# A two-layer graph network: counting edges by base-56 digits, and gathers of k in bursts that wait for landing

## The diff under test

Edges are counted in a table of 56 by 56 (a node's number as two digits of base 56) in place of 25 by 125. The table is stored to memory and loaded back as 25 by 125, and the rounds of the count stand in other places between the products. A burst holds 16 gathers of one column and is issued when the whole burst ahead of it has landed; the pace by dense units is gone.

```diff
-    KG = 11
+    DIGITS = 56
+    KG = 16
-    BURST = 16
-    LEAD = [8, 1]
-    PACE = [5.0, 5.5]
-    def units_before(l, n):
-        if n == 0 or n % BURST:
-            return 0
-        units = LEAD[l] + PACE[l] * (n // BURST)
-        return int(units) if units <= PLAIN else PLAIN + int(2 * (units - PLAIN))
+    COUNTS_AT = 8
+    EDGES_AT = 4
...
+        bursts = [[[st for st in gathered[l] if st % RC == c][i:i + KG] for c in range(RC)
+                   for i in range(0, sum(st % RC == c for st in gathered[l]), KG)] for l in range(2)]
+        def bursts_landed(l, m, g):
+            return sum(len(burst) for i, burst in enumerate(bursts[l][:m]) if i % 2 == g)
...
# TensorE
-                            last = pe.matmul(bank[7][0:NT, 0:TN], hhi[part][:, j, :], hlo[part][:, j, :],
+                            last = pe.matmul(bank[7][0:DIGITS, 0:DIGITS], hhi[part][:, j, :], hlo[part][:, j, :],
...
-                    pe.wait_ge(cnt_ready, 1)
+                    pe.wait_ge(counts_loaded, 16)
                     pe.transpose(bank[7][0:TN, 256:256 + NT], counts, ident[0:NT, 0:NT]).then_inc(sums_done, 1)
...
-                    for n in range(0, WT, 2):
+                    done = 0
+                    for n in range(WT):
                         w_products(n)
-                        w_products(n + 1)
-                        hist(n // 2)
+                        if done < 3 * (n + 1) // 4:
+                            hist(done)
+                            done += 1
...
# ScalarE
+                        if t == COUNTS_AT:
+                            act.wait_ge(cnt_ready, 1)
+                            act.dma_start(node_counts.rearrange("(a b) -> a b", a=DIGITS), digit_counts).then_inc(counts_stored, 16)
+                        if t == COUNTS_AT + 2:
+                            act.wait_ge(counts_stored, 16)
+                            act.dma_start(counts, node_counts[0:N].rearrange("(t p) -> t p", p=TN)).then_inc(counts_loaded, 16)
...
# GpSimd
-                for n, st in enumerate(gathered[l]):
-                    m = n // KG
-                    if n % KG == 0 and m >= 2:
-                        pool.wait_ge(s["k_gathered"][m % 2], 16 * KG * (m // 2))
-                    if units_before(l, n) > 0:
-                        pool.wait_ge(s["dense_done"], 2 * UNITS + units_before(l, n))
-                    nc.gpsimd.indirect_dma_start(
+                for m, burst in enumerate(bursts[l]):
+                    if m >= 1:
+                        pool.wait_ge(s["k_gathered"][(m - 1) % 2], 16 * bursts_landed(l, m, (m - 1) % 2))
+                    for st in burst:
+                        nc.gpsimd.indirect_dma_start(
...
# VectorE: the one-hots of a round, the first 4 rounds ahead of the edge rows and the rest behind them
-                    for one_hot, digit, numbers, size in ((hhi[part], d_hi_16, hi_numbers, NT), (hlo[part], d_lo_16, lo_numbers, TN)):
+                        for one_hot, digit in ((hhi[part], d_hi_16), (hlo[part], d_lo_16)):
```

More of the change, by code:

```diff
@@ L50, in rgat_kernel @@
     assert HCOLS * TN == E and HROUNDS * NT == HCOLS and HROUNDS == R * DC - 1
+    DIGITS = 56
+    assert DIGITS * DIGITS >= N and DIGITS <= TN
     ORDER_P = max(d for d in range(1, TN + 1) if (E - 1) % d == 0)
@@ L56, in rgat_kernel @@
     LOOP = 20
-    KG = 11
-    assert STEPS % LOOP == 0 and LOOP % GS == 0 and LOOP % AHEAD == 0 and LOOP % RC == 0 and STEPS % (2 * KG) == 0
+    KG = 16
+    assert STEPS % LOOP == 0 and LOOP % GS == 0 and LOOP % AHEAD == 0 and LOOP % RC == 0
     U = 5
@@ L123, in rgat_kernel @@
     E_SPOTS = [[205, 207], [194]]
-    def units_before(l, n):
-        if n == 0 or n % BURST:
-            return 0
-        units = LEAD[l] + PACE[l] * (n // BURST)
-        return int(units) if units <= PLAIN else PLAIN + int(2 * (units - PLAIN))
-    assert all(units_before(l, n) <= PLAIN + len(ORDER) - 2 * TURN // 3 for l in range(2) for n in range(STEPS - FOUND[l]))
+    COUNTS_AT = 8
+    EDGES_AT = 4
     assert max(FOUND) <= ROWS and KCOLS * PER[1] <= 512
@@ L145, in rgat_kernel @@
     step_tiles = nc.dram_tensor("step_tiles", (STEPS,), I16, kind="Internal").ap()
+    node_counts = nc.dram_tensor("node_counts", (DIGITS * DIGITS,), F32, kind="Internal").ap()
     cursor = nc.dram_tensor("cursor", (N + P, 1), F32, kind="Internal").ap()
@@ L230, in k_at @@
             return k_edge[:, at * HEADS[l]:(at + 1) * HEADS[l]]
+        bursts = [[[st for st in gathered[l] if st % RC == c][i:i + KG] for c in range(RC)
+                   for i in range(0, sum(st % RC == c for st in gathered[l]), KG)] for l in range(2)]
         def k_landed(l, c, g):
-            return sum(1 for n, st in enumerate(gathered[l]) if st % RC <= c and n // KG % 2 == g)
+            return sum(len(burst) for m, burst in enumerate(bursts[l]) if burst[0] % RC <= c and m % 2 == g)
+        def bursts_landed(l, m, g):
+            return sum(len(burst) for i, burst in enumerate(bursts[l][:m]) if i % 2 == g)
         def k_found_at(l, q):
@@ L341, in rgat_kernel @@
         as_numbers = lambda ap, n: ap.bitcast(BF16)[:, 0:n * HA].rearrange("p (a n) -> p a n", n=n)
[L342 to L345, removed]
+        hlo = [as_numbers(ring[0:TN, i, 0:D], DIGITS) for i in range(3)]
+        hhi = [as_numbers(ring[0:TN, 3, i * 256:(i + 1) * 256], DIGITS) for i in range(3)]
+        digits = ring[0:TN, 4, 64:D].bitcast(BF16)[:, 0:DIGITS]
+        assert HA * DIGITS <= 512
         d_lo_16, d_hi_16 = d_y.bitcast(BF16)[:, 0:HCOLS], d_i.bitcast(BF16)[:, 0:HCOLS]
@@ L350, in rgat_kernel @@
         counts = same[0:NT, 2 * P:2 * P + TN]
+        digit_counts = same[0:DIGITS, 3 * P:3 * P + DIGITS]
         q2_row, k2_row = big[:, MASKS_AT:MASKS_AT + D], big[:, AMAX_AT:AMAX_AT + D]
@@ L445, in rgat_kernel @@
         ends_ready, tiles_stored, tiles_ready = (sem(n) for n in ("ends_ready", "tiles_stored", "tiles_ready"))
+        counts_stored, counts_loaded = sem("counts_stored"), sem("counts_loaded")
         start_ready, cursor_ready, sort_step, sort_moved = (sem(n) for n in
@@ L747, in hist_end @@
                 def hist_end():
-                    pe.matmul(bank[7][0:NT, 0:TN], zero_bf[:, 0:NT], zero_bf[:, 0:TN], start=False, stop=True
+                    pe.matmul(bank[7][0:DIGITS, 0:DIGITS], zero_bf[:, 0:DIGITS], zero_bf[:, 0:DIGITS], start=False, stop=True
                               ).then_inc(counts_done, 1)
                 def turn_counts():
-                    pe.wait_ge(cnt_ready, 1)
+                    pe.wait_ge(counts_loaded, 16)
                     pe.transpose(bank[7][0:TN, 256:256 + NT], counts, ident[0:NT, 0:NT]).then_inc(sums_done, 1)
@@ L764, in _ @@
                     pe.wait_ge(consts_ready, 2)
-                    pe.matmul(bank[7][0:NT, 0:TN], zero_bf[:, 0:NT], zero_bf[:, 0:TN], start=True, stop=False)
+                    pe.matmul(bank[7][0:DIGITS, 0:DIGITS], zero_bf[:, 0:DIGITS], zero_bf[:, 0:DIGITS], start=True, stop=False)
                     pe.wait_ge(qk_loaded, 32)
                     pe.wait_ge(s["qk_copied"], 2)
-                    for n in range(0, WT, 2):
+                    done = 0
+                    for n in range(WT):
                         w_products(n)
-                        w_products(n + 1)
-                        hist(n // 2)
-                        if n % DC == 0 and n > 0:
+                        if done < 3 * (n + 1) // 4:
+                            hist(done)
+                            done += 1
+                        if n % DC == 1 and n > DC:
                             w_turns(n // DC - 1)
-                    hist(WT // 2)
                     w_turns(R - 1)
-                    hist(WT // 2 + 1)
                     pe.wait_ge(s["qk_copied"], 2 + WT)
@@ L784, in flats @@
                                 first_turn(t - 1)
-                    done = WT // 2 + 2
                     rest = HROUNDS - done
@@ L792, in _ @@
                         flats(2 * n, 2 * n + 2)
+                    flats(2 * rest, COUNTS_AT + 5)
                     turn_counts()
-                    flats(2 * rest, 2 * rest + 2)
+                    flats(COUNTS_AT + 5, COUNTS_AT + 6)
                     sum_counts()
-                    flats(2 * rest + 2, NT)
+                    flats(COUNTS_AT + 6, NT)
                     first_turn(NT - 1)
@@ L1035, in _ @@
             act.wait_ge(consts_ready, 1)
-            nc.scalar.copy(hi_numbers, small[0:TN, c_it]).then_inc(numbers_set, 1)
-            nc.scalar.copy(lo_numbers, iota_n[0:TN, :]).then_inc(numbers_set, 1)
+            nc.scalar.copy(digits, iota_n[0:TN, 0:DIGITS]).then_inc(numbers_set, 1)
             act.wait_ge(consts_ready, 2)
@@ L1390, in _ @@
                 pool.wait_ge(lanes_ready, 1)
-                for n, st in enumerate(gathered[l]):
-                    m = n // KG
-                    if n % KG == 0 and m >= 2:
-                        pool.wait_ge(s["k_gathered"][m % 2], 16 * KG * (m // 2))
```

(31 more changed lines are left out.)

## The computation

```python
def rgat_conv(x, W, q, k, b, src, dst, etype, heads, ...):
    xr = einsum('nd,rdf->rnf', x, W)           # three dense products a node
    oi, oj = xr[etype, dst], xr[etype, src]
    alpha = leaky_relu(oi @ q + oj @ k, 0.2)   # one number an edge and head
    e = exp(alpha - segment_max(alpha, dst)[dst])
    a = e / (segment_sum(e, dst)[dst] + 1e-16)
    return segment_sum(a * oj, dst) + b
h   = elu(rgat_conv(x, W1, q1, k1, b1, ...))   # 4 heads
out = layernorm(x + rgat_conv(h, W2, q2, k2, b2, ...))   # 1 head
```

## Baseline

| | |
|---|---|
| median of 3 runs | 2863.11 us (2859.1 to 2863.45) |
| the profiled execution's own time | 2836.65 us, span 2835.0 us |
| TensorE (PE) busy | 2565.2 us (90%) |
| GpSimd (POOL) busy | 1614.9 us (57%) |
| VectorE (DVE) busy | 1374.2 us (48%) |
| gathers of k (L1397) | 700, 689.7 us busy, 985 ns each |
| chain that ended last | 82% TensorE, 7% issue, 4% unknown queue, 3% VectorE |

### Profiler output for the unedited kernel

One profiled execution on the slowest core, in us unless ns is written; L12 is line 12 of the kernel. 1 busy time (PEld: TensorE's weight loads), 2 busy tenths in 40 slices (PEclk: granted clock), 3 DMA queues, 4 the chain that ended last, 5 costly groups with the idle time before them and its releaser, 6 DMA issues.

```text
span 2835.0 us, 42701 instructions
## 1 busy us (share of the span) xinstructions
PE 2565.2 (90%) x10313; PEld 1688.0 (60%) x10313; DVE 1374.2 (48%) x2633; ACT 1034.5 (36%) x2986; POOL 1614.9 (57%) x1671
## 2 busy tenths in 40 slices
PE   7998889888989999999998999999998999999997
PEld 3754545555568888888886556566554444444444
DVE  8546454453567777777779133333232222222222
ACT  1110000000048787887876210000002445444444
POOL 1367565555456566666663676666613666666664
PEclk9999999999999999999999999999998999999999
DMA  8541333322268888888883222222226998998886
GB/s 287 145 128 39 83 79 80 86 74 59 67 193 270 261 261 265 267 264 262 264 254 117 65 77 61 77 80 75 77 66 190 305 287 293 297 293 290 296 285 211
DMA packets 164379, 505.14 MB, mean 178 GB/s; under 512 B 55699, under 2 KB 61372, under 8 KB 164031
## 3 DMA queue, kind: packets, MB, share of 16 engines
q0 software_dynamic: 95664, 354.41, 40.6%
q1 hardware_dynamic: 54449, 143.18, 15.7%
q10 hardware_dynamic: 14156, 6.11, 1.0%
HBM read 423.99 MB, written 79.53 MB: 178 GB/s over the span
## 4 chain that ended last, share of the span: by engine, by line
PE 82%; issue 7%; another core or an unknown queue 4%; DVE 3%; DMA 2%; POOL 1%; ACT 0%; DVEq 0%; ACTq 0%; SPq 0%; POOLq 0%
PE banks L954 26%; PE banks L992 21%; PE banks L1016 11%; PE banks L1012 11%; PE banks L839 7%; PE banks L670 3%; PE banks L860 1%; DMA big<-in_W_turned 1%; PE banks L855 1%; DVE big L1875 1%; POOL big L1397 1%; PE banks L663 1%; PE banks L733 1%; PE banks L681 1%
## 5 line engine op out<-in xcount | busy, mean ns | idle before, releaser
L1422 POOL DMA_INDIRECT ring<-xr_table,row_idx x704 | 670.7, 953 | 466.5 <-issue 149.5
L1397 POOL DMA_INDIRECT big<-k_table,row_idx x700 | 689.7, 985 | 404.6 <-issue 201.6
L1201 ACT ACTIVATE work<-work,wE 128x125 f32<-128x125 f32 x1760 | 552.6, 388 | 153.4 <-PE banks L992 117.2
L992 PE MATMUL banks<-ring,work 128*125 128x193 f32 x2816 | 510.4, 335 | 58.9 <-issue 39.8
L992 PEld LDWEIGHTS banks<-ring,work 128*125 128x125 f32 x2816 | 459.4, 189 | 105.0 <-issue 86.9
L954 PE MATMUL banks<-work 128*125 128x384 f32 x1440 | 502.8, 490 | 11.8 <-issue 11.0
L1875 DVE TENSOR_TENSOR big<-big,banks 125x772 f32 x440 | 421.6, 958 | 167.5 <-PE banks L992 149.7
L1740 DVE TENSOR_TENSOR ring<-ring,banks 125x384 f32<-125x384 f32 x300 | 162.5, 552 | 557.9 <-PE banks L954 341.6
L954 PE MATMUL banks<-big,work 128*125 128x384 f32 x1080 | 392.1, 506 | 8.4 <-DVE ring L1740 6.6
L954 PEld LDWEIGHTS banks<-work 128*125 128x125 f32 x1440 | 265.1, 189 | 185.9 <-issue 20.5
L1223 ACT ACTIVATE work<-rel,wE 128x125 f32<-128x125 f32 x440 | 213.2, 484 | 321.0 <-PE banks L1016 256.2
(11 more groups left out here) (267 smaller groups left out, 2021.4 us busy)
## 6 DMA issues: line engine op xcount, KB each, us to landing
xr_table<-ring SPq DMA_DIRECT2D x75, 337.8 KB
xr_table<-ring SPq DMA_DIRECT2D x75, 336.9 KB
work<-in_L_gnn_W SPq DMA_DIRECT2D x36, 384.0 KB, 6.7
ring<-xr_table,row_idx POOLq DMA_INDIRECT x704
big<-k_table,row_idx POOLq DMA_INDIRECT x700
work<-in_x_turned SPq DMA_DIRECT2D x25, 375.0 KB, 9.6
out<-work SPq DMA_DIRECT2D x25, 336.0 KB
work<-in_x SPq DMA_DIRECT2D x23, 336.0 KB
```

The source lines that it names most:

```text
L992: last = pe.matmul(bank[2 * slot + half][0:TN, m * HW:(m + 1) * HW], one_hots[l][:, slot, h, :], row[:, half * HB2 + m * HW:half * HB2 + ( ...
L1201: last = nc.scalar.activation(one_hots[l][:, slot, h, :], hot[:, slot, :], ACT.Copy, scale=wE[:, bass.ds(st, 1), h:h + 1].rearrange("p a b ...
L1397: nc.gpsimd.indirect_dma_start(k_at(l, st), None, ktab[l], bass.IndirectOffsetOnAxis(ap=row_idx[:, st:st + 1], axis=0)).then_inc(s["k_gath ...
L1422: nc.gpsimd.indirect_dma_start(row_slot(l, st % GS), None, xrtab[l], bass.IndirectOffsetOnAxis(ap=row_idx[:, st:st + 1], axis=0)).then_inc ...
```

## A guess before measuring

The prediction took layer 1's products to be bound by TensorE, waiting in two places on gathers of k. Gains of 35 us there, 4 in the preparation and nothing in layer 2 took 39 off 2863: 2824 us, range 2785 to 2860.

## On the chip

The edit cost 21.3% of the run time.

The changed kernel is slower. Its median is 3451.53 us (3440.13 to 3464.57) against 2859.03 us (2818.2 to 2865.5) for the kernel before: ratio 1.2128 [1.2075, 1.2181]. The forecast was 2824 us. The profiled execution took 3457.48 us, with a span of 3455.8 us, 620.8 us longer than the span before.

What follows compares the result with a forecast made beforehand.

Steps and rivals of the forecast that it cites:

- with the same rest behind: Layer 1 products: gathers end at 679 to 738 us against 751, the rest unchanged, so the stage ends 35 us sooner (13 to 72).
- Layer 2 at nothing: Layer 2, with the same pacing but fewer waits, was given no gain.
- A wait of 22 us: End of layer 1's gathers: TensorE stands still from 728.9 us until the last has landed; most of 22 us goes.
- A sign in the trace of before: Layer 1, 206 to 295 us: 64 unpaused gathers hold up stores; pauses save perhaps half of VectorE's 27 us of waits.
- the 2.83 that the forecast charged: Layer 1 gathers: each of 24 bursts adds about 2.83 us of landing, 68 us in all.
- its stated way to the slower side: Layer 1: bursts land in 8 us under load, gathers end 52 us later, about 2911 us in all; slower had chance 0.11.
- The preparation: Count by 56 digits: 112 elements an edge in place of 150, with a trip through memory; 4 us gain.

## Review

### Why the prediction was wrong

**The main cause.** With the pace by dense units gone, GpSimd issues gathers of k at a sustained 14.4 to 14.9 in 20 us instead of 12.3 to 13.4, and TensorE then gets through one instruction each 1.40 us only, a matmul each 2.80 us, until the gathers are over (the crawl). The counter of its finished products, for which VectorE and ScalarE wait, rises at that pace too, 16.80 us for a product of six matmuls, even while TensorE stands. TensorE did 515 matmuls in the 510 us of gathers in layer 1, and 261 in the 446 us of layer 2. Two runs show that the rate is the cause: taking only the pace out of the kernel before gave 3513.09 us, and adding only a pause of 3.36 us behind each 16 gathers to the changed kernel gave 2825.28 us, ratio 1.0081 [1.0048, 1.0114].

**The step that failed: "with the same rest behind".** The prediction let the gathers end sooner and kept the dense products as they were, taking GpSimd's gathers and TensorE's products for independent, tied only by the waits. The gathers did end sooner: the last one of layer 1 started at 662 us in place of 748. But the products were slowed meanwhile. At the pace before, 598 us for 1630 matmuls, the 515 matmuls done beside the gathers are worth 189 us, so 321 of the 510 were lost. Some 54 of these came back, since the products behind the last gather ran undisturbed at 0.31 us a matmul instead of 0.37. The stage was 267 us longer, where the forecast had it 35 shorter.

**Layer 2 at nothing.** It lost most, 354 us up to its edge steps. The forecast gave it "the same pacing but fewer waits" as layer 1, and so nothing; the missing pace slowed TensorE there too.

**A wait of 22 us that was none.** The forecast's first gain was 22 us in which TensorE would stand still, from 728.9 us on, for the last gathers of layer 1. It was read off the chain of waits, which runs through GpSimd's gathers there while TensorE works. TensorE's own timeline before the change shows it multiplying until 748.26 us and waiting for 3.05:

```profile
744.23 4.03 PE L954 MATMUL banks<-work 128*125 128x384 f32 x12
751.32 0.67 PE L895 MATMUL banks<-ident,big 128*110 128x128 f32 x4 [3.05 <-DMA big<-k_table,row_idx]
```

**A sign in the trace of before was misread.** From 206 to 295 us the kernel before ran 64 gathers without a pause, and VectorE waited 11.83 and 14.77 us for no engine. The forecast took these for stores held up by gathers, and so for a gain to come. But SyncE issued no store at all between 250 and 301.90 us, and its queue moved nothing from 255 to 300:

```profile
249.90 0.52 SPq L574 DMA_DIRECT2D ring<-in_L_gnn_W  x1
301.90 1.78 SPq L584 DMA_DIRECT2D xr_table<-ring  x4
```

Nor were the products late. TensorE's timeline in that trace:

```profile
266.87 4.03 PE L954 MATMUL banks<-big,work 128*125 128x384 f32 x12
...
283.01 1.34 PE L860 MATMUL banks<-qk_node,big 125*128 125x300 f32 x2 [10.17 <-DVE big L1665]
...
294.14 0.48 PE L954 MATMUL banks<-work 128*125 128x384 f32 x1 [1.43 <-issue]
297.64 0.80 PE L954 MATMUL banks<-work 128*125 128x384 f32 x1 [3.02 <-issue]
```

Products are taken in order: those that VectorE added at 281.63 and 298.36 us were the two of the first line, finished at 268.97 and 270.91. The counter of finished products, for which VectorE waits, rose for them only at 281.50 and 298.33, 12.5 and 27.4 us late; for the four products that ended from 255.78 to 262.60 it had risen within 0.02 us. It is the crawl, already there before the change: the counting fell behind while TensorE still multiplied at full pace, then TensorE stood for VectorE and slowed down itself, with 26 matmuls from 280 to 300 us, where 54.5 is the stage's mean. A run of gathers without a pause did this in 90 us; the change made the same run of them 510 us long.

**What held.** The gathers of k did run ahead, and TensorE's wait for the last of layer 1, 3.05 us, is gone. A burst's landing cost 1.6 us and not the 2.83 that the forecast charged, nor the 8 us of its stated way to the slower side; that way sought the loss in gathers that come too late, and they came too early.

**The preparation.** The count by 56 digits was given 4 us of gain. The first dense product started at 132.3 us against 130.5, 1.8 later: TensorE's chain now has the trip through memory in it, after:

```profile
88.35 6.80 DMA node_counts<-same
95.17 4.69 DMA same<-node_counts
```

VectorE's wait at the end of that chain hardly moved (20.20 us after, 20.62 before). The one-hots of the count did become cheaper for VectorE, 57.5 us instead of 74.6, off the path. With the old gathers put back the kernel took 2803.22 us, ratio 1.0021 [0.998, 1.0063], which shows no gain and can't rule out 4 us.

**What stays open.** Which resource the gathers take from TensorE isn't shown. It isn't memory or the DMA engines (6 GB/s, and the gathers' queue 1.8% of them, in the crawl), nor the rows (half the rows per gather: 3439.75 us, still slow). Nor is it shown why TensorE's finished instructions are counted late. VectorE's counts aren't late beside it (in the crawl a lookup of VectorE ended at 409.65 us, and its count rose at 409.66), so not every engine's counter is slowed. That TensorE crawls because it can run only so far ahead of the counting fits the 46 instructions that go without a gap after a stop of 55.30 us, but no run tests it.

### What to carry to other kernels

A pace on a helper engine's stream of small gathers may protect more than its buffers: before it is taken out, look in the trace for a stretch where the gathers already run without a pause, and see what the other engines do there. "Issue" idle in equal steps on a busy engine, while another engine issues many small transfers, is a sign to test with a short pause in that stream, and so is a reader that starts long after the last matmul of what it reads; here 3.36 us for each 16 gathers decided over 20% of the time. Keep the sustained rate of such gathers under what the kernel is seen to bear, here some 13.5 in 20 us. And a stretch of the chain of waits that runs through one engine doesn't say that another stood still: that is read from its own timeline.

### What the runs showed of the hardware that was not expected

- Gathers at a sustained 14.4 to 15.2 in 20 us leave TensorE one instruction per 1.40 us; at 13.3 and 13.7 the loss is 1.5% [0.2%, 2.7%], at 12.4 and 12.6 0.8%. In the three kernels that crawl it set in 29 to 68 us behind the first gather of a layer and ended 16 to 28 us behind the last.
- It goes by gathers: 48 rows a us in half-size gathers do it, 86 rows a us in whole ones at 13.4 in 20 us don't.
- TensorE's granted clock fell to 0.50 in the crawl (354 to 409 us, TensorE standing), the lower of its levels (1.2 GHz), after it had been nearly idle; a matmul took 0.80 us in place of 0.48. Beside one matmul each 2.80 us that is a consequence, and it cost nothing of its own.
- The counter of TensorE's finished products rose 12.5 and 27.4 us late in a run of 64 gathers before the change, and in the crawl in steps of 16.80 us for six matmuls, also while TensorE stood; undisturbed it rose within 0.02 us of the last matmul.
- While the crawl goes on, the profile shows no releaser for the single matmuls, and stops of 55.30 us that are no loss beyond it: 50 matmuls in 140.1 us with them, and the same 2.80 us each without.
